# A Mamba block and a ternary MLP on one core: the residual of the first half is added by TensorE, and the low part of the MLP's input is taken out of the bank by VectorE

## The chip, the cores and the metric

The kernel runs on one core of one Trainium2 chip. The metric is the device time of one execution in microseconds (us), lower is better. Five engines work side by side, each through its own program in order, and wait for one another by semaphores: TensorE (PE; its weight loads are shown as PEld), VectorE (DVE), ScalarE (ACT), GpSimd (POOL) and SyncE (SP), which only issues DMA here.

## What is computed

The input `x` has 4 sequences of 2048 tokens with 256 features. In short:

```
y  = layernorm(x)
xp, res = split(y @ W_in.T)                    # 512 + 512 features
xc = silu(causal_conv4(xp) + conv_b)
B, C, dt = split(xc @ W_x.T); dt = softplus(dt @ W_dt.T + b_dt)
h_n(t) = exp(A_n dt) h_n(t-1) + dt B_n xc      # 16 states n for each of 512 features
x1 = x + silu(sum_n h_n C_n + D xc + res) @ W_out.T
z  = layernorm(x1)
out = x1 + mlp(z)      # silu(z w1) * (z w2) -> gelu(h1) -> gelu(h2) -> w3, ternary weights with scales
```

## The kernel before

Pass A works on 32 chunks of 256 tokens. Pass B then runs the second MLP layer (h2) and the last one (w3) over 16 blocks of 512 tokens; the change does not touch it. Between the passes lie `x1` and the first hidden layer in DRAM.

**One body of pass A.** For chunk c the recurrences of the 16 states run one after the other. For each state n: POOL makes the inputs `ub` (two buffers, L760 and L761), ACT makes the decays by an exponential for each half of the features (L1020, three PSUM banks in turn), DVE scans the two halves (L1145) into `h` (two buffers), PE turns `h` by eight 128x128 transposes in two groups of four, one for each half of the tokens (L1439, two banks), and DVE adds each turned half, times C, to `acc` (L1158). DVE's order is: scan n+1, then add n. Each group of turns waits for the scan of its state and for the add that frees its bank. ACT carries the last column of each state on (L992).

**Work between the states.** Everything else is cut into pieces that are put between these steps: the norm, projection and conv of the chunks after (stages `norm` for c+2 and `front` for c+1), the output projection of the chunk before (`post`, c-1) and the first MLP layers of the chunks c-1 to c-4 (`mlp`). The tables PE_AT, DVE_AT, ACT_AT, POOL_AT and SP_AT, written out by hand, say at which place each piece stands. PE and ACT have 32 places in a body (two for each state: PE's place 2n lies between the two groups of turns of state n, place 2n+1 behind them; ACT's place 2n between the two decays, 2n+1 behind them), DVE 48, POOL and SP 16. Places of `mlp` count on over the bodies: place 51 of PE is place 19 of the next body. The letters after a dot are the pieces of a job. On PE an f32 product of 256 columns appears as two instructions, an fp32r product or a transpose as one.

**Banks.** The jobs of PE share three PSUM banks. `count_pieces` gives each job the bank that is held to the earliest time by the estimates in `read_out`, and PE waits for the release of that bank's last job (`wait_bank`). The engine that reads a bank releases it (`take`, `freed`).

**The way from `out` to the MLP.** PE multiplies `gT` (the gate's output, turned) with `w_out` (L1390) into the bank `out`. ACT copies it to `x1_sb` (x_sb in the profile's names; L802 is the line of the helper `take`). POOL adds the input rows `x_res` (L770), which SP loaded. ACT sums the rows (L833), makes the mean (L836), the squares (L839), the log and the exponential (L844, L848); POOL normalizes to `xn2` (L779); PE turns it into the bank `yn` (L1403); ACT copies it twice, rounded to fp32r (`xT_high`, L932) and whole (`xT`); POOL takes the difference `xT_low` (L784). The first MLP products (uu, gg; L1413) take the high and the low part with the same weights, so that the result keeps f32's precision. The jobs h0 to h3 (L1427) are the next layer's, for which POOL makes the low part `act1_low` (L788). ACT's silus stand in two visits, at places 10 and 26 of a body, each between two table loads (L978, L986).

Of the kernel before, what the change touches and what calls it, by code (L numbers as in the profile page):

```python
# [24 lines left out]
F32 = mybir.dt.float32  # L25
# [14 lines left out]
def program(nc, x, w_in, conv_w, conv_b, w_x, w_dt, b_dt, a_log, d_skip, w_out,  # L40
# [26 lines left out]
    with ExitStack() as ctx:  # L67
# [80 lines left out]
        xT = sb("xT", [P, KD, T], where=a_only)  # L148
# [103 lines left out]
        sum2_ready = sem("sum2_ready")  # L252
# [6 lines left out]
        xT_low_ready = sem("xT_low_ready")  # L259
# [9 lines left out]
        def after(eng, s, value):  # L269
# [8 lines left out]
            norm={29: ('xn', 'xp0.a'), 31: ('xp0.b', 'xp1.a', 'xp1.b')},  # L278
            front={0: ('conv0.a',), 1: ('conv0.b',), 2: ('conv0.c', 'conv0.d'), 3: ('conv1.a', 'conv1.b'), 4: ('conv1.c',), 5: ('conv1.d',), 10: ('ssm.a',), 11: ('ssm.b',), 13: ('dtc',), 23: ('acc0.a', 'acc0.b', 'acc0.c'), 25: ('acc1.a', 'acc1.b', 'acc1.c')},
            post={10: ('gT0',), 13: ('gT1',), 14: ('out.a',), 16: ('out.b',), 17: ('out.c', 'out.d')},  # L280
            mlp={32: ('yn',), 51: ('uu0.a', 'uu0.b'), 52: ('uu1.a', 'uu1.b'), 54: ('uu2.a', 'uu2.b', 'uu3.a', 'uu3.b', 'gg0.a'), 57: ('gg0.b', 'gg1.a', 'gg1.b'), 59: ('gg2.a', 'gg2.b', 'gg3.a'), 61: ('gg3.b',), 71: ('h0.a', 'h0.b', 'h0.c'), 72: ('h0.d', 'h1.a'), 73: ('h1.b', 'h1.c'), 75: ('h1.d',), 78: ('h2.a', 'h2.b'), 80: ('h2.c', 'h2.d'), 82: ('h3.a',), 83: ('h3.b', 'h3.c', 'h3.d')})
        DVE_AT = dict(gated=(88, 88, 90, 93))
        ACT_AT = dict(sums=4, x1=22, sums2=24, logs=6, logs2=28, xn=31, xp=(2, 5), silu=(10, 26), ssm=16, z=18, soft=21, acc=(27, 31), gT=17, high2=40, high=(66, 66, 67, 70), z_out=(77, 80, 85, 89), a_dt=31)
        POOL_AT = dict(low2=21, x1=11, normalize=9, normalize2=17, dt=14, u=15, low=(33, 36, 34, 35))
        SP_AT = dict(x=0, x1=12, res=12, write_b=4, b=(11, 14, 1, 6), z_out=(35, 40, 41, 44))
# [10 lines left out]
        def by_dve(place):  # L296
# [3 lines left out]
                    "gT0": by_act(ACT_AT["gT"]), "gT1": by_act(ACT_AT["gT"]) + 0.1, "out": by_act(ACT_AT["x1"]), "yn": by_act(ACT_AT["high2"]) + 0.3}  # L300
# [388 lines left out]
        def _(pool):  # L689
# [75 lines left out]
            def post(c, n):  # L765
                if n == POOL_AT["x1"]:
                    wait_taken(pool, "out", c)
                    pool.wait_ge(xres_in, 16 * (c + 1))
                    rows = x1_sb[:, c % 2].rearrange("p q d -> p (q d)")
                    nc.gpsimd.tensor_tensor(rows, rows, x_res[:].rearrange("p q d -> p (q d)"), ALU.add).then_inc(x1_ready, 1)  # L770

            def mlp(c, s):
# [8 lines left out]
                if s == POOL_AT["low2"]:  # L781
                    pool.wait_ge(xT_high_ready, c + 1)
                    wait_taken(pool, "yn", c)
                    nc.gpsimd.tensor_tensor(xT_low[:], xT[:], xT_high[:].bitcast(F32), ALU.subtract).then_inc(xT_low_ready, 1)  # L784
# [5 lines left out]

            bodies(norm, front, scan, post, mlp, lambda: None, NS)
            ending(post, mlp, NS)


        @block.scalar
        def _(act):
# [29 lines left out]

            def sums2(c):
                act.wait_ge(x1_ready, c + 1)
# [3 lines left out]
                for q in range(NT):  # L832
                    last = nc.scalar.activation(xn2[:, q], x1_sb[:, c % 2, q], ACT.Copy, accum_out=row_sum2[:, q:q + 1])  # L833
# [77 lines left out]
            def post(c, n):  # L911
                if n == ACT_AT["x1"]:
                    after(act, x1_out[c % 2], 16 * (c // 2))
                    after(act, xn2_ready, c - 1)
                    take("out", c, x1_sb[:, c % 2].rearrange("p q d -> p (q d)"), bank("out", c))
# [664 lines left out]
```

## Time and profile before

| | |
|---|---|
| median of 3 runs | 2770.33 us (2767.93 to 2770.92) |
| the profiled execution | 2770.33 us, its span 2768.3 us |
| busy in the span | PE 2589.8 us (94%), PEld 2294.0 (83%), DVE 2251.8 (81%), ACT 1967.7 (71%), POOL 1770.6 (64%) |
| granted TensorE clock, mean | 0.983 of full |
| DMA | 198.74 MB, mean 72 GB/s |

The span runs from the first to the last instruction. Busy time is the union of the instructions' durations; a row's duration holds the filling and emptying of the engine's pipeline too, so for PE the distance from one start to the next says what an instruction costs among others of its kind. Pass A takes the first 2150 us or so, pass B the rest.

### The profile page before, as it was taken

What the parts mean: (1) busy time and instruction counts of PE and PEld (TensorE: products, weight loads), DVE (VectorE), ACT (ScalarE), POOL (GpSimd) and SP (SyncE); (2) the same over time, 40 slices, a digit from 0 to 9 for tenths busy, and PEclk for the clock granted to TensorE, in tenths of its full rate; (3) what the DMA queues carried; (4) which work ended last, traced back from release to release, by engine and by line L of the source; (5) the groups of instructions that cost most, each with busy time, mean ns of one, the idle gap of its engine ahead of it and who ended that gap; (6) DMA issues with size and microseconds to landing.
All of it is one profiled execution on the core that took longest, in us unless ns stands there. A gap on an engine that the chain in (4) does not pass through costs nothing.

```text
span 2768.3 us, 48558 instructions
## 1 busy us (share of the span) xinstructions
PE 2589.8 (94%) x17026; PEld 2294.0 (83%) x17026; DVE 2251.8 (81%) x2891; ACT 1967.7 (71%) x4134; POOL 1770.6 (64%) x1547
## 2 busy tenths in 40 slices
PE   6679999999999999999999999999978999999998
PEld 5558888888888888888888888888867888888887
DVE  4999999999999999999999999999971455554444
ACT  7898888888888888888888888888774322222221
POOL 3788888888888888888888888888862000000000
PEclk8899999999999999999999999999989999999999
DMA  6112112112112121121111121211131322222210
GB/s 232 43 44 73 58 59 70 58 58 66 59 62 70 62 75 61 59 70 58 59 66 59 62 70 62 74 62 59 62 115 65 122 92 77 77 91 78 92 61 32
DMA packets 130151, 198.74 MB, mean 72 GB/s; under 512 B 16368, under 2 KB 93296, under 8 KB 129904
## 3 DMA queue, kind: packets, MB, share of 16 engines
q1 hardware_dynamic: 129904, 195.57, 22.0%
q8 instruction: 140, 2.29, 0.3%
q14 instruction: 107, 0.88, 0.1%
HBM read 144.68 MB, written 50.86 MB: 71 GB/s over the span
## 4 chain that ended last, share of the span: by engine, by line
PE 65%; DVE 17%; issue 9%; ACT 6%; POOL 1%; DMA 1%; DVEq 0%; POOLq 0%; SPq 0%; ACTq 0%
PE banks L1427 17%; PE banks L1465 17%; PE banks L1439 10%; DVE h L1145 9%; PE banks L1339 7%; DVE acc L1158 5%; PE banks L1477 4%; PE banks L1390 4%; DVE silu L1130 3%; PE banks L1350 2%; PE banks L1413 2%; ACT banks L1020 2%; DMA w_again<-in_w 1%; PE banks L1381 1%; PE banks L1403 0%
## 5 line engine op out<-in xcount | busy, mean ns | idle before, releaser
L1145 DVE TENSOR_TENSOR_SCAN h<-banks,ub 128x512 f32<-128x512 f32 x1024 | 1196.3, 1205 | 47.4 <-ACT banks L1020 40.9
L761 POOL TENSOR_TENSOR ub<-u,b_row 128x1020 f32<-128x1020 f32 x512 | 1214.1, 2371 | 0.3 <-issue 0.2
L1158 DVE SCALAR_TENSOR_TENSOR acc<-banks,c_tok,acc 128x512 f32<-128x512 f32 x1024 | 717.6, 734 | 73.7 <-PE banks L1439 73.6
L1020 ACT ACTIVATE banks<-dt,neg_a 128x510 f32<-128x510 f32 x1024 | 698.6, 687 | 65.9 <-DVE h L1145 65.0
L1439 PE MATMUL banks<-ident,h 128*128 128x128 f32 x4096 | 598.5, 278 | 107.2 <-DVE acc L1158 69.6
L1439 PEld LDWEIGHTS banks<-ident,h 128*128 128x128 f32 x4096 | 479.2, 142 | 195.5 <-DVE h L1145 115.7
L1427 PE MATMUL banks<-act_high,h_rounded 128*128 128x256 f32 x2048 | 518.0, 293 | 13.0 <-POOL act_low L788 11.7
L1427 PE MATMUL banks<-act_low,h_rounded 128*128 128x256 f32 x2048 | 497.4, 282 | 0.0
L1427 PEld LDWEIGHTS banks<-act_high,h_rounded 128*128 128x128 f32 x2048 | 391.3, 191 | 19.7 <-issue 19.1
L1465 PE MATMUL banks<-act_high,h_rounded 128*128 128x512 f32 x1024 | 398.8, 389 | 0.0
L1465 PE MATMUL banks<-act_low,h_rounded 128*128 128x512 f32 x1024 | 398.7, 389 | 0.0
L1427 PEld LDWEIGHTS banks<-act_low,h_rounded 128*128 128x128 f32 x2048 | 392.0, 191 | 0.1
L1059 ACT ACTIVATE wide<-banks,scales 128x512 f32<-128x512 f32 x128 | 88.1, 688 | 409.2 <-PE banks L1465 409.2
L760 POOL TENSOR_TENSOR ub<-b_u,enter 128x4 f32<-128x4 f32 x512 | 104.8, 205 | 268.8 <-DVE h L1145 263.4
L1413 PE MATMUL banks<-xT_high,w_rounded 128*128 128x256 f32 x1024 | 266.4, 296 | 5.4 <-ACT silu L965 3.1
L1221 DVE CAST act_high<-wide 128x512 fp32r<-128x512 f32 x128 | 54.0, 422 | 264.7 <-PE banks L1477 235.7
L1339 PE MATMUL banks<-xp,conv_diag 128*128 128x256 f32 x1024 | 252.2, 379 | 2.5 <-ACT xp L802 2.4
L1413 PE MATMUL banks<-xT_low,w_rounded 128*128 128x256 f32 x1024 | 250.2, 280 | 0.0
L1465 PEld LDWEIGHTS banks<-act_high,h_rounded 128*128 128x128 f32 x1024 | 192.3, 188 | 39.9 <-issue 0.2
L1465 PEld LDWEIGHTS banks<-act_low,h_rounded 128*128 128x128 f32 x1024 | 192.3, 188 | 39.5
L1413 PEld LDWEIGHTS banks<-xT_high,w_rounded 128*128 128x128 f32 x1024 | 193.3, 189 | 8.8 <-ACT silu L965 3.9
L1339 PEld LDWEIGHTS banks<-xp,conv_diag 128*128 128x128 f32 x1024 | 179.4, 190 | 20.4 <-issue 2.9
(117 smaller groups left out, 4007.5 us busy)
## 6 DMA issues: line engine op xcount, KB each, us to landing
b_row<-b_scratch SPq DMA_DIRECT2D x128, 512.0 KB, 4.0
z_scratch<-z_out SPq DMA_DIRECT2D x128, 256.0 KB, 2.1
zl<-z_scratch SPq DMA_DIRECT2D x32, 1024.0 KB, 8.0
x_sb<-in_x SPq DMA_DIRECT2D x32, 256.0 KB, 4.3
x_res<-in_x SPq DMA_DIRECT2D x32, 256.0 KB, 3.4
h_full<-in_h SPq DMA_DIRECT2D x2, 4096.0 KB, 17.9
x_scratch<-x_sb SPq DMA_DIRECT2D x32, 256.0 KB, 2.9
xr<-x_scratch SPq DMA_DIRECT2D x16, 512.0 KB, 4.8
```

The source lines that it names most:

```text
L760: nc.gpsimd.tensor_tensor(ub[:, n % 2, :, 0], b_u[:, n], enter[:, n], ALU.add).then_inc(ub_ready, 1)
L761: nc.gpsimd.tensor_tensor(ub[:, n % 2, :, 1:], u[:, :, 1:], b_row[:, n // QUARTER % 2, n % QUARTER:n % QUARTER + 1, 1:].to_broadcast([P, E ...
L1020: nc.scalar.activation(decay_half(k)[:, :, 1:], dt[:, par, 2 * i:2 * i + 2, 1:], ACT.Exp, scale=neg_a[:, n:n + 1]).then_inc(decay_ready, 1)
L1145: nc.vector.tensor_tensor_scan(h[:, n % 2, 2 * i:2 * i + 2].rearrange("p e t -> p (e t)"), banks[:, k % DECAYS, :], ub[:, n % 2, 2 * i:2 * ...
L1158: nc.vector.scalar_tensor_tensor(out=acc[:, par, q], in0=turned[q], scalar=c_tok[:, par, q, n:n + 1], in1=acc[:, par, q], op0=ALU.mult, op ...
L1339: last = nc.tensor.matmul(into[:, i * T:(i + 1) * T], conv_diag[:, e, tap], xp[:, e, tap:tap + T], start=(tap == 0), stop=(tap == TAPS - 1))
L1390: last = nc.tensor.matmul(into[:, q * DIM:(q + 1) * DIM], gT[:, e, q * P:(q + 1) * P], w_out_sb[:, e], start=(e == 0), stop=(e == ET - 1))
L1413: last = nc.tensor.matmul(into[:, i * T:(i + 1) * T], weights[:, d, o * P:(o + 1) * P], rows[:, d], start=(d == 0 and rows is xT_high), st ...
L1427: last = nc.tensor.matmul(into[:, i * T:(i + 1) * T], rounded["h1"][:, k, o * P:(o + 1) * P], rows[:, c % 2, k], start=(k == 0 and rows is ...
L1439: last = nc.tensor.transpose(turned[q][:, e * P:(e + 1) * P], h[:, n % 2, e, q * P:(q + 1) * P], ident[:])
L1465: last = nc.tensor.matmul(into, rounded["h2"][:, k, o * P:(o + 1) * P], part[:, k], start=(k + i == 0), stop=(k == KH - 1 and i == 1))
L1477: last = nc.tensor.matmul(into[:, i * DIM:(i + 1) * DIM], part[:, k, q * P:(q + 1) * P], rounded["w3"][:, k], start=(k == 0 and part is ac ...
```

## The change

The residual: POOL's add of `x_res` and the summing copies of ACT go. PE begins `out` with a product of the identity and `x_res` in each half of the tokens, and ACT's `add_rows` copies `x1` out of the bank with the sums as accumulator output. `out.a` and `out.c` now hold the identity's product and one of the four with `w_out`, `out.b` and `out.d` the other three.

The low part: ACT's copy `xT` and the buffer go; DVE takes the difference from the bank `yn`, behind the add of state 2, and releases the bank.

The tables: nearly every place in PE_AT, ACT_AT, POOL_AT and SP_AT is another.

```diff
@@ tables
         PE_AT = dict(
-            norm={29: ('xn', 'xp0.a'), 31: ('xp0.b', 'xp1.a', 'xp1.b')},
-            front={0: ('conv0.a',), 1: ('conv0.b',), 2: ('conv0.c', 'conv0.d'), 3: ('conv1.a', 'conv1.b'), 4: ('conv1.c',), 5: ('conv1.d',), 10: ('ssm.a',), 11: ('ssm.b',), 13: ('dtc',), 23: ('acc0.a', 'acc0.b', 'acc0.c'), 25: ('acc1.a', 'acc1.b', 'acc1.c')},
-            post={10: ('gT0',), 13: ('gT1',), 14: ('out.a',), 16: ('out.b',), 17: ('out.c', 'out.d')},
-            mlp={32: ('yn',), 51: ('uu0.a', 'uu0.b'), 52: ('uu1.a', 'uu1.b'), 54: ('uu2.a', 'uu2.b', 'uu3.a', 'uu3.b', 'gg0.a'), 57: ('gg0.b', 'gg1.a', 'gg1.b'), 59: ('gg2.a', 'gg2.b', 'gg3.a'), 61: ('gg3.b',), 71: ('h0.a', 'h0.b', 'h0.c'), 72: ('h0.d', 'h1.a'), 73: ('h1.b', 'h1.c'), 75: ('h1.d',), 78: ('h2.a', 'h2.b'), 80: ('h2.c', 'h2.d'), 82: ('h3.a',), 83: ('h3.b', 'h3.c', 'h3.d')})
-        DVE_AT = dict(gated=(88, 88, 90, 93))
-        ACT_AT = dict(sums=4, x1=22, sums2=24, logs=6, logs2=28, xn=31, xp=(2, 5), silu=(10, 26), ssm=16, z=18, soft=21, acc=(27, 31), gT=17, high2=40, high=(66, 66, 67, 70), z_out=(77, 80, 85, 89), a_dt=31)
-        POOL_AT = dict(low2=21, x1=11, normalize=9, normalize2=17, dt=14, u=15, low=(33, 36, 34, 35))
-        SP_AT = dict(x=0, x1=12, res=12, write_b=4, b=(11, 14, 1, 6), z_out=(35, 40, 41, 44))
+            norm={28: ('xn',), 29: ('xp0.a', 'xp0.b'), 30: ('xp1.a',), 31: ('xp1.b',)},
+            front={0: ('conv0.a',), 2: ('conv0.b', 'conv0.c'), 3: ('conv0.d', 'conv1.a'), 5: ('conv1.b', 'conv1.c', 'conv1.d'), 11: ('ssm.a', 'ssm.b'), 13: ('dtc',), 23: ('acc0.a', 'acc0.b', 'acc0.c'), 25: ('acc1.a', 'acc1.b'), 26: ('acc1.c',)},
+            post={12: ('gT0',), 13: ('gT1',), 14: ('out.a',), 15: ('out.b',), 17: ('out.c', 'out.d')},
+            mlp={32: ('yn',), 51: ('uu0.a',), 52: ('uu0.b', 'uu1.a'), 53: ('uu1.b',), 54: ('uu2.a', 'uu2.b', 'uu3.a', 'uu3.b', 'gg0.a'), 57: ('gg0.b', 'gg1.a'), 58: ('gg1.b',), 59: ('gg2.a', 'gg2.b', 'gg3.a'), 61: ('gg3.b',), 71: ('h0.a', 'h0.b', 'h0.c', 'h0.d'), 72: ('h1.a',), 73: ('h1.b',), 74: ('h1.c', 'h1.d'), 79: ('h2.a',), 80: ('h2.b', 'h2.c', 'h2.d'), 81: ('h3.a',), 83: ('h3.b', 'h3.c', 'h3.d')})
+        DVE_AT = dict(low2=56, gated=(87, 88, 89, 93))
+        ACT_AT = dict(sums=5, x1=23, sums2=24, logs=5, logs2=24, xn=31, xp=(0, 1), silu=(10, 26), ssm=16, z=17, soft=21, acc=(28, 30), gT=17, high2=35, high=(61, 64, 66, 67), z_out=(78, 80, 84, 89), a_dt=31)
+        POOL_AT = dict(normalize=4, normalize2=13, dt=13, u=15, low=(33, 36, 34, 35))
+        SP_AT = dict(x=0, x1=14, res=15, write_b=4, b=(14, 14, 1, 6), z_out=(35, 36, 42, 43))
...
-"yn": by_act(ACT_AT["high2"]) + 0.3}
+"yn": by_dve(DVE_AT["low2"])}
@@ POOL
-                if n == POOL_AT["x1"]:
-                    wait_taken(pool, "out", c)
-                    pool.wait_ge(xres_in, 16 * (c + 1))
-                    rows = x1_sb[:, c % 2].rearrange("p q d -> p (q d)")
-                    nc.gpsimd.tensor_tensor(rows, rows, x_res[:].rearrange("p q d -> p (q d)"), ALU.add).then_inc(x1_ready, 1)
...
-                if s == POOL_AT["low2"]:
-                    pool.wait_ge(xT_high_ready, c + 1)
-                    wait_taken(pool, "yn", c)
-                    nc.gpsimd.tensor_tensor(xT_low[:], xT[:], xT_high[:].bitcast(F32), ALU.subtract).then_inc(xT_low_ready, 1)
@@ ACT
+            def add_rows(c):
+                wait_full(act, "out", c)
+                after(act, x1_out[c % 2], 16 * (c // 2))
+                after(act, xn2_ready, c - 1)
+                for q in range(NT):
+                    last = nc.scalar.activation(x1_sb[:, c % 2, q], bank("out", c)[:, q * DIM:(q + 1) * DIM], ACT.Copy, accum_out=row_sum2[:, q:q + 1])
+                last.then_inc(freed("out", c), 1)
+
             def sums2(c):
-                act.wait_ge(x1_ready, c + 1)
+                wait_taken(act, "out", c)
+                act.sem_inc(x1_ready, 1)
                 after(act, xn2_ready, c)
                 if c >= 1:
                     wait_full(act, "yn", c - 1)
-                for q in range(NT):
-                    last = nc.scalar.activation(xn2[:, q], x1_sb[:, c % 2, q], ACT.Copy, accum_out=row_sum2[:, q:q + 1])
-                last.then_inc(sum2_ready, 1)
-                act.wait_ge(sum2_ready, c + 1)
...
                 if n == ACT_AT["x1"]:
-                    after(act, x1_out[c % 2], 16 * (c // 2))
-                    after(act, xn2_ready, c - 1)
-                    take("out", c, x1_sb[:, c % 2].rearrange("p q d -> p (q d)"), bank("out", c))
+                    add_rows(c)
...
                 if s == ACT_AT["high2"]:
                     wait_full(act, "yn", c)
-                    after(act, xT_low_ready, c)
                     nc.scalar.activation(xT_high[:].rearrange("p k t -> p (k t)"), bank("yn", c), ACT.Copy).then_inc(xT_high_ready, 1)
-                    take("yn", c, xT[:].rearrange("p k t -> p (k t)"), bank("yn", c))
@@ DVE
+                if s == DVE_AT["low2"]:
+                    dve.wait_ge(xT_high_ready, c + 1)
+                    nc.vector.tensor_tensor(xT_low[:].rearrange("p k t -> p (k t)"), bank("yn", c), xT_high[:].rearrange("p k t -> p (k t)").bitcast(F32),
+                                            ALU.subtract).then_inc(freed("yn", c), 1)
@@ PE
                         if part == "a":
                             for j in range(2):
                                 wait_taken(pe, f"gT{j}", c)
-                        for e in range(ET // 2 * (quarter % 2), ET // 2 * (quarter % 2 + 1)):
+                            pe.wait_ge(xres_in, 16 * (c + 1))
+                        if quarter % 2 == 0:
+                            nc.tensor.matmul(into[:, q * DIM:(q + 1) * DIM], ident[:], x_res[:, q], start=True, stop=False)
+                        for e in (range(0, 1), range(1, ET))[quarter % 2]:
                             last = nc.tensor.matmul(into[:, q * DIM:(q + 1) * DIM], gT[:, e, q * P:(q + 1) * P], w_out_sb[:, e],
-                                                    start=(e == 0), stop=(e == ET - 1))
+                                                    start=False, stop=(e == ET - 1))
...
-                        pe.wait_ge(xT_low_ready, c + 1)
+                        wait_taken(pe, "yn", c)
```

## Rows read from the trace of the kernel before

**Rows 1.** The page: the chain that ended last, shares by engine.
```profile
PE 65%; DVE 17%; issue 9%; ACT 6%; POOL 1%; DMA 1%; DVEq 0%; POOLq 0%; SPq 0%; ACTq 0%
```

**Rows 2.** Timeline of DVE in body 15: start, duration, idle before.
```profile
994.64 4.55 DVE L1145 TENSOR_TENSOR_SCAN h<-banks,ub 128x512 f32<-128x512 f32 x4
...
1013.12 1.23 DVE L1145 TENSOR_TENSOR_SCAN h<-banks,ub 128x512 f32<-128x512 f32 x1 [0.86 <-ACT banks L1020]
...
1026.06 0.75 DVE L1158 SCALAR_TENSOR_TENSOR acc<-banks,c_tok,acc 128x512 f32<-128x512 f32 x1 [0.44 <-PE banks L1439]
...
1037.40 0.75 DVE L1158 SCALAR_TENSOR_TENSOR acc<-banks,c_tok,acc 128x512 f32<-128x512 f32 x1 [1.19 <-PE banks L1439]
1038.78 0.75 DVE L1158 SCALAR_TENSOR_TENSOR acc<-banks,c_tok,acc 128x512 f32<-128x512 f32 x1 [0.63 <-PE banks L1439]
...
1043.00 2.39 DVE L1145 TENSOR_TENSOR_SCAN h<-banks,ub 128x512 f32<-128x512 f32 x2
...
1058.14 4.55 DVE L1145 TENSOR_TENSOR_SCAN h<-banks,ub 128x512 f32<-128x512 f32 x4
```

**Rows 3.** The scan's line over the whole span: durations, first and last start.
```profile
L1145 DVE TENSOR_TENSOR_SCAN h<-banks,ub x1024: 1189/1207/1226, 40.3 to 2080.8; 128x512 f32<-128x512 f32 x171
```

**Rows 4.** Windows: busy us of PE, PEld, DVE, ACT, POOL; clock, DMA.
```profile
994.60:1058.10 63.50, 61.24 (x438) 54.95 (x437) 60.38 (x73) 54.67 (x120) 55.31 (x49) 1.00 0.20 64
1044.20:1058.10 13.90, 13.06 (x92) 11.14 (x91) 13.90 (x22) 8.65 (x21) 13.69 (x13) 1.00 0.19 57
```

**Rows 5.** The chain in order of time, around body 15.
```profile
1022.22 0.63 PE banks L1439 x4
1022.85 1.88 PE banks L1427 x16
1024.73 0.86 PE banks L1390 x4
1025.59 0.87 PE banks L1439 x8
```

**Rows 6.** Timeline of ACT in body 15.
```profile
1031.60 0.65 ACT L802 ACTIVATE x_sb<-banks 128x512 f32<-128x512 f32 x1
1032.08 0.75 ACT L1020 ACTIVATE banks<-dt,neg_a 128x510 f32<-128x510 f32 x1
1032.77 0.30 ACT L992 ACTIVATE carry<-h,keep 128x4 f32<-128x4 f32 x1
...
1033.65 0.42 ACT L833 ACTIVATE xn<-x_sb 128x256 f32<-128x256 f32 x1
...
1034.59 0.20 ACT L836 ACTIVATE minus_mean<-row_sum 128x2 f32<-128x2 f32 x1
...
1043.44 0.69 ACT L1020 ACTIVATE banks<-dt,neg_a 128x510 f32<-128x510 f32 x1
```

**Rows 7.** Groups by line.
```profile
L770 POOL TENSOR_TENSOR x_sb<-x_sb,x_res 128x512 f32<-128x512 f32 x32 | 41.4, 1295 | 41.2 <-ACT x_sb L802 41.2
L784 POOL TENSOR_TENSOR xT_low<-xT,xT_high 128x512 fp32r<-128x512 f32 x32 | 41.4, 1294 | 0.0
...
L1229 DVE TENSOR_TENSOR prod_e<-banks,s_row 128x512 f32<-128x512 f32 x32 | 22.0, 687 | 7.9 <-PE banks L1477 7.4
...
L844 ACT ACTIVATE log_var<-row_square,eps 128x2 f32<-128x2 f32 x32 | 9.1, 284 | 0.0
...
L848 ACT ACTIVATE rstd<-log_var 128x2 f32<-128x2 f32 x32 | 6.1, 190 | 0.0
```

**Rows 8.** Timeline of PE at the end of body 15.
```profile
1054.44 1.10 PE L1321 MATMUL banks<-xnT,w_in_sb 128*128 128x256 f32 x4 [0.78 <-ACT xnT L802]
...
1056.67 2.75 PE L1321 MATMUL banks<-xnT,w_in_sb 128*128 128x256 f32 x12
1060.52 0.66 PE L1439 MATMUL banks<-ident,h 128*128 128x128 f32 x4 [1.10 <-DVE h L1145]
```

**Rows 9.** Timeline of PE near the end of pass A.
```profile
2123.23 0.55 PE L1427 MATMUL banks<-act_high,h_rounded 128*128 128x256 f32 x1 [3.04 <-POOL act_low L788]
```

More of the change, by code:

```diff
@@ L147, in program @@
         xn2 = sb("xn2", [P, NT, DIM], where=a_only)
-        xT = sb("xT", [P, KD, T], where=a_only)
         xT_high = sb("xT_high", [P, KD, T], F32R, where=a_only)
@@ L250, in program @@
         x1_out = [sem(f"x1_out{n}") for n in range(2)]
-        sum2_ready = sem("sum2_ready")
         stats2_ready = sem("stats2_ready")
@@ L258, in program @@
         xT_high_ready = sem("xT_high_ready")
-        xT_low_ready = sem("xT_low_ready")
         act1_high_ready = sem("act1_high_ready")
@@ L299, in program @@
         read_out = {"xn": by_act(ACT_AT["xn"]), "ssm": by_act(ACT_AT["ssm"]), "dtc": by_act(ACT_AT["z"]) + 1.0,
-                    "gT0": by_act(ACT_AT["gT"]), "gT1": by_act(ACT_AT["gT"]) + 0.1, "out": by_act(ACT_AT["x1"]), "yn": by_act(ACT_AT["high2"]) + 0.3}
+                    "gT0": by_act(ACT_AT["gT"]), "gT1": by_act(ACT_AT["gT"]) + 0.1, "out": by_act(ACT_AT["x1"]), "yn": by_dve(DVE_AT["low2"])}
         for j in range(2):
@@ L763, in scan @@
                     between(n)
-            def post(c, n):
-                if n == POOL_AT["x1"]:
-                    wait_taken(pool, "out", c)
-                    pool.wait_ge(xres_in, 16 * (c + 1))
-                    rows = x1_sb[:, c % 2].rearrange("p q d -> p (q d)")
-                    nc.gpsimd.tensor_tensor(rows, rows, x_res[:].rearrange("p q d -> p (q d)"), ALU.add).then_inc(x1_ready, 1)
             def mlp(c, s):
@@ L789, in mlp @@
                                             ALU.subtract).then_inc(act1_ready, 1)
-            bodies(norm, front, scan, post, mlp, lambda: None, NS)
-            ending(post, mlp, NS)
+            nothing = lambda c, n: None
+            bodies(norm, front, scan, nothing, mlp, lambda: None, NS)
+            ending(nothing, mlp, NS)
         @block.scalar
```

## The prediction, made before the change was run

> **What bounds the kernel now.** I read the page first, then the busy time of the engines in one chunk, the chain that ended last in order of time, the timelines of ScalarE (ACT), VectorE (DVE) and TensorE (PE) in that chunk, the groups by line, and the waits. The page's chain is mostly PE, then DVE [rows 1]. That is an average over two very different passes, so I took one chunk out of the steady scan: chunk body 15, whose first scan of a state starts at 994.64. The next one's starts at 1058.14 [rows 2], so this body is 63.5 us long. The scans run from 40.3 to 2080.8 [rows 3], nearly 32 bodies: 63.8 us on average, so one body stands for all. In it PE is busy for 61.2 us and DVE for 60.4 us [rows 4]: two engines within 4% of the period, so the period is set by how their work interleaves.
>
> The chain in time says who hands over to whom [rows 5]: DVE scans state 0, PE follows, and at 1022.22 PE starts the turn of state 7 as soon as DVE has added state 6. From there PE never waits until the projections of the next chunk. ACT meanwhile has its own unbroken run: from taking `out` at 1031.60 to the exponential at 1043.44 no row shows an idle [rows 6]. That exponential (state 13, second half) is only just in time: DVE's scan pair of that state takes 2.39 instead of 2.33 us [rows 2], so it waits 0.06 us for ACT. After it DVE is busy for 13.90 of 13.90 us until the next body [rows 4]. So the body's end is the date of that exponential plus 13.9 us of DVE work, and PE's path reaches DVE at nearly the same date: DVE last waits for PE just before, 0.63 us at 1038.78 [rows 2]. DVE's other waits in the body are 0.86 (for ACT, behind the table loads and silu of the conv), 0.44 and 1.19 (for PE).
>
> **The change, part by part.**
>
> The residual moves to PE. Two products of the identity with `x_res` (128x256 f32) come in, and POOL's add goes (1.30 us, [rows 7]). PE's price: the four `out` instructions of 1024.73, which are two such products, take 0.86 us [rows 5]. So PE gets 0.86 us a chunk. It lies in the stretch in which PE has no idle, so I count it whole. (The fp32r products are cheaper: 16 in 1.88, 0.12 us each; at that price the two would be 0.23.)
>
> The Trainium skill (VectorE: DVE Perf Modes, the section on the TRN2 errata) prices a matmul at 6 + N cycles at 2.4 GHz, 0.11 us for 256 columns. FP8 and Floating Point Precision, TensorE Precision Notes, has true FP32 go through the array four times. The row of 0.86 us for two agrees with the second; by the first alone the path through PE would be 0.64 us a chunk shorter, a rival below.
>
> PE's order changes too, and this matters more. Before, `out.d` follows h2 (32 fp32r products) and four groups of turns from 1022.22. After, `h3.a` (place 81, step 17) stands ahead of `out.c` and `out.d`. From 1022.22 to the end of `out.d` PE then has: four turns of four (8 take 0.87, so 1.74), h2 and h3.a (40 products at 1.88/16, so 4.70), `out` with the residual (20 instructions at 0.86/4, so 4.30) [rows 5]. Sum 10.74: `out.d` is issued by 1032.96 and lands some 0.15 later, 1033.1. Is PE at 1022.22 on time? Up to there I walked the places: the subtraction added to DVE, h0.d and h1.d moved and gT0 moved two places, and PE again has to wait for DVE's add of state 6, so it starts within 0.1 us of before.
>
> ACT. It loses a 128x512 copy for `xT`, the two summing copies (0.94 us from 1033.65 to the mean at 1034.59) and the plain take of `out` (0.48 us from 1031.60 to the next start), and gains `add_rows`, two summing copies out of PSUM [rows 6]. I price these at 0.94 too, as the rows that they resemble. `logs2` and its exponential move ahead of the gate's silu: 0.28 and 0.19 us [rows 7]. The dt work (`z`) moves one place up and waits some 0.2 us for PE. Before, ACT stood at the carry at 1032.77; without the take it is 0.48 earlier, with the wait 0.2 later: it comes to `add_rows` at about 1032.5, and now waits for PE: it starts at 1033.1. Behind it wait the exponentials of states 12 and 13, the squares, and the table load with eight silus: for those silus PE waits (its banks), for the exponentials DVE. The sum: 1033.13, + 0.94 (`add_rows`), + 0.88 (carry and exponential, which stood ahead of the sums, 1032.77 to 1033.65), + 9.54 (from the mean at 1034.59 to the end of the exponential, 1044.13), + 0.47 (log, exp) = 1044.96. Before it was 1044.13. That is **+0.83 us a body**, and DVE's 13.9 us behind it do not shrink: its gates move (87, 88, 89, 93) but their number stays.
>
> DVE. It gains `xT_low` out of the bank: 0.69 us, as the product out of a bank of 128x512 in L1229 [rows 7]. It stands after the add of state 2, three steps ahead of the 0.86 us wait for ACT [rows 2]. ACT's date there comes from DVE's scan of state 3, which stands ahead of the new instruction; so it is no later than before. So the 0.69 is covered, and I count 0. If that cover is gone it costs 0.69. Queued behind it are all later scans and adds, for which PE and ACT wait. The release of the `yn` bank (h0 uses it next, some 0.3 us later by my walk) comes with it.
>
> POOL loses 2.59 us (the two 1.29 us operations of [rows 7]) and `xn2` moves to step 13, where POOL waited for DVE. POOL's waits are for DVE, so I count 0. SP: `store_x1` and `load_res` fall behind `read_b` at step 14, the stores of z to steps 3, 4, 10, 11. Each blocked SP until its bank was taken already; what follows (b rows, x1, the residual) still has over 10 us. 0. The banks come in another order; the closest calls I found are gg1.a behind the take of acc0 and gg3.a behind that of acc1, both with about 0.5 us left.
>
> The projections move: before, three of four pieces (12 instructions, 2.75 us) stand behind the last turn of a body, where PE has to wait for DVE's first scan anyway, and it waits 1.10 [rows 8]. After, only one (4 instructions) stands there. 8 x 0.216 = 1.7 us of work goes ahead of the turn and PE idles that much more at the boundary. Ahead of the turn DVE is the late one by then, and the wait for `xnT` (0.78, [rows 8]) is filled. I count 0, and up to 0.5 for the range.
>
> The end of the pass. Once, without scans around it, the way from `out` to `xT_low` is shorter: POOL's two operations go, and `xn2` no longer stands between the lows for which PE waits 3.04 [rows 9]. I estimate -1.6 us, from -3 to 0.
>
> The sum: 31 bodies have an `out` chain: 31 x 0.83 = 25.7, less 1.6. The profiled execution took 2770.33 us (span 2768.3), which is also the median of the runs: 2770.33 + 24.1 = 2794.4, **2794**. Bounds for this case: if ACT hides its part and only PE's path counts, PE is 0.86 later, less the 0.3 to 0.4 that DVE has in hand at state 11, 0.5 a body: 2783. If the boundary costs 0.5 too: 1.3 a body, 2809.
>
> **The rivals.** What a measurement of this kernel can tell from no change is about 0.2%, 5.5 us.
>
> Faster. ACT and POOL are relieved, the new order spreads PE's work, and DVE's waits shrink. In favour: DVE waits 3.1 us a body [rows 2], and three of the four waits are for PE, which the tables rearrange. Floor: PE busy 61.24 + 0.86 = 62.1, 1.4 below 63.5: 2770 - 43 = 2727. With half of DVE's waits gone: 63.5 + 0.69 - 1.55 = 62.64, 2743. It decides if the turns of states 8 to 11 come more than 0.7 us earlier than the walk says. Against: in that stretch PE is busy throughout and gets more work.
>
> No change. ACT is not late for `add_rows`, because PE delivers `out.d` by 1032.5: then 1032.5 + 0.94 + 0.88 + 9.54 + 0.47 = 1044.33, +0.20 a body, 2775. This needs PE 0.6 us faster than the rows say.
>
> The same by another way: the f32 products with the identity cost what an fp32r product does, 0.23 for the two in place of 0.86. Then `out.d` comes 0.63 us earlier, and the body gets +0.2 as well: 2775. The row of 1024.73 speaks against it. The Trainium skill (VectorE: DVE Perf Modes, the section on the TRN2 errata) would bring it about with its 6 + N cycles.
>
> Slower still. Both additions lie on the path: 0.86 + 0.69 = 1.55 a body, 31 x 1.55 = 48: 2818. It decides if the wait of 0.86 for ACT moves with the subtraction, that is if ACT too waits for DVE there, or if `yn`'s late release holds h0.
>
> **How the numbers follow.** My case 0.60; slower still 0.12; no change 0.13 (0.02 of it through a cheap product); faster 0.15. The range 2757 to 2815 leaves out most of the faster case and the end of the slowest. The likeliest case's own range is 2783 to 2809. Slower by over 0.2%: 0.72; within: 0.13; faster: 0.15.
>
> **What would show it.** Scan of state 0 to the next: 64.3 us in place of 63.5. PE's new identity rows: four instructions a chunk, 0.86 together. ACT waits for PE before `add_rows`, about 0.6. DVE's wait at state 5 falls from 0.86 to about 0.2, and `xT_low` takes about 0.69 on DVE. DVE waits for ACT at state 13, 0.3 or more. PE's idle at the body's start grows from 1.1 to over 2. I am wrong if PE gets to state 7 much earlier or later than before, or if the wait at state 13 is not there.

## The result, and the profile after

| | before | after |
|---|---|---|
| median, side by side on one chip | 2769.66 us (2767.93 to 2770.92, 4 runs) | 2812.53 us (2811.05 to 2813.61, 4 runs) |
| span of the profiled execution | 2768.3 us | 2810.7 us |
| granted TensorE clock, mean | 0.983 | 0.974 |

The ratio is 1.0154, with a 95% interval of 1.0137 to 1.0173: 42.9 us slower, where 24 were forecast. The page of the kernel after, its busy times and its row of the clock:

```profile
PE 2619.4 (93%) x17154; PEld 2338.5 (83%) x17154; DVE 2284.3 (81%) x2923; ACT 1947.2 (69%) x4070; POOL 1696.1 (60%) x1483
...
PEclk8889999999999999999999999999988999999999
```

PE is busy for 29.6 us more, and the mean clock is lower by 0.009.

**Where the 43 us lie.** The scans' line, after, for [rows 3]:

```profile
L1137 DVE TENSOR_TENSOR_SCAN h<-banks,ub x1024: 1191/1209/1225, 40.0 to 2124.3; 128x512 f32<-128x512 f32 x171
```

The last scan starts 43.5 us later (2124.3 against 2080.8), and everything behind it takes about 1 us less: the pass of the scans holds the whole loss. I took the length of each body from the starts of these rows (every 32nd scan). Bodies are counted from 0, so that the one at 994.64 in the kernel before is body 15. Before, bodies 3 to 30 are all 63.51 us long, within 0.02. After, they come in two kinds:

```
64.28 64.28 64.28 ...  16 of 28 bodies, mean 64.30
65.62 65.73 65.69 ...  12 of 28 bodies, mean 65.68
```

The timeline of DVE, after, shows one of each side by side: the body from 950.28 takes 64.28 us, the next one 65.72.

```profile
950.28 4.55 DVE L1137 TENSOR_TENSOR_SCAN h<-banks,ub 128x512 f32<-128x512 f32 x4
...
1014.56 4.55 DVE L1137 TENSOR_TENSOR_SCAN h<-banks,ub 128x512 f32<-128x512 f32 x4
...
1080.28 4.55 DVE L1137 TENSOR_TENSOR_SCAN h<-banks,ub 128x512 f32<-128x512 f32 x4
```

So the 43.5 us are 28 x 0.80 = 22.3 that every body pays, 12 x 1.38 = 16.5 that twelve of them pay on top, and 4.9 in the first three bodies and the last (262.3 us together before, 267.2 after), less 0.2 by which the first scan starts earlier.

**What the long bodies have.** The windows of the kernel after: the two bodies, and then the stretch right behind the first turn of each. Columns: window, its length, busy us of PE, PEld, DVE, ACT and POOL with their instructions, granted clock, share of the DMA engines, GB/s.

```profile
950.30:1014.60 64.30, 61.46 (x441) 55.80 (x440) 61.48 (x75) 54.05 (x117) 53.06 (x47) 1.00 0.21 63
1014.60:1080.30 65.70, 63.27 (x441) 57.23 (x440) 61.43 (x75) 54.05 (x117) 53.01 (x47) 0.97 0.20 62
952.70:956.00 3.30, 2.73 (x20) 2.37 (x21) 3.30 (x4) 3.03 (x7) 3.30 (x3) 1.00 0.00 0
1017.00:1020.40 3.40, 3.40 (x13) 2.94 (x14) 2.75 (x3) 2.47 (x6) 3.40 (x3) 0.53 0.00 0
```

Both bodies hold 441 instructions of PE, and ACT, DVE and POOL do the same work in them to within 0.05 us. Only PE's busy time differs, by 1.81 (12 such bodies hold 21.7 of the 29.6 us of the page), and the granted clock: 0.53 in the stretch behind 1017.00, thus nearly all of it at the lower of the two levels, 1.2 GHz, where the same place in the undisturbed body (952.70) has 1.00, the level of 2.4 GHz. The timeline of PE, after, at the start of the undisturbed body:

```profile
952.66 0.65 PE L1434 MATMUL banks<-ident,h 128*128 128x128 f32 x4 [2.22 <-DVE h L1137]
953.15 0.60 PE L1398 MATMUL banks<-ident,xn 128*128 128x128 f32 x4
953.59 1.03 PE L1331 MATMUL banks<-xp,conv_diag 128*128 128x256 f32 x4
```

and at the start of the long one:

```profile
1013.69 1.03 PE L1313 MATMUL banks<-xnT,w_in_sb 128*128 128x256 f32 x4
1016.94 0.90 PE L1434 MATMUL banks<-ident,h 128*128 128x128 f32 x4 [2.22 <-DVE h L1137]
1017.63 1.06 PE L1398 MATMUL banks<-ident,xn 128*128 128x128 f32 x4
1018.49 1.92 PE L1331 MATMUL banks<-xp,conv_diag 128*128 128x256 f32 x4
```

The same instructions, in the same order, behind the same idle of 2.22 us: 1.03 us for the conv's four in the one, 1.92 in the other. In that stretch DVE scans state after state and needs a turn from PE for each, so the delay reaches it: it is busy for 2.75 of 3.40 us there, and for all 3.30 in the undisturbed body. That idle was 1.10 before [rows 8]; only one piece of the projections (the row of 1013.69) stands behind the last turn now, where three stood.

**The 0.80 that every body pays.** The timeline of ACT, after, in the undisturbed body, for [rows 6]:

```profile
985.37 0.60 ACT L789 ACTIVATE z_out<-banks 128x512 f32<-128x512 f32 x1 [0.50 <-PE banks L1422]
...
988.85 0.38 ACT L819 ACTIVATE x_sb<-banks 128x256 f32<-128x256 f32 x1
989.13 0.19 ACT L819 ACTIVATION_READ_ACCUMULATOR x_sb<-banks 128x1 f32 x1
989.22 0.38 ACT L819 ACTIVATE x_sb<-banks 128x256 f32<-128x256 f32 x1
989.49 0.20 ACT L819 ACTIVATION_READ_ACCUMULATOR x_sb<-banks 128x1 f32 x1
...
999.75 0.69 ACT L1008 ACTIVATE banks<-dt,neg_a 128x510 f32<-128x510 f32 x1
```

The exponential of state 13, second half, starts 49.47 us after its body; before it was 1043.44 - 994.64 = 48.80 [rows 2, 6]: 0.67 later. From its start to the next body are 14.81 us, and 14.70 before: 0.11 more. This body is 64.28 long, 0.78 more than before. ACT waits 0.50 for PE, but at the take of a finished job (`z_out`) two places before `add_rows`; ahead of `add_rows` (988.85) no row shows an idle. DVE, for [rows 2], starts its two scans of state 13 at 48.89 us of its body, where before it was 1043.00 - 994.64 = 48.36, so it is itself 0.53 later by then:

```profile
999.17 2.52 DVE L1137 TENSOR_TENSOR_SCAN h<-banks,ub 128x512 f32<-128x512 f32 x2
```

The new rows by line, and two rows of PE's timeline that show the price of one product with the identity (two instructions, 0.43 us from start to start):

```profile
L1383 PE MATMUL banks<-x_res,ident 128*128 128x256 f32 x128 | 38.4, 382 | 2.5 <-ACT gT L789 2.5
...
L1112 DVE TENSOR_TENSOR xT_low<-banks,xT_high 128x512 fp32r<-128x512 f32 x32 | 21.7, 678 | 1.9 <-ACT xT_high L921 1.9
```

```profile
986.49 0.59 PE L1383 MATMUL banks<-x_res,ident 128*128 128x256 f32 x2
986.92 1.89 PE L1385 MATMUL banks<-w_out_sb,gT 128*128 128x256 f32 x8
```

### The profile page after: what moved, and what is told of

It is laid out like the page before. It is cut to its first block and busy times, and to the rows that moved or that the text cites. A ratio compares the mean times of both kernels' runs of the same rounds, so it can differ in the third digit from the quotient of the medians.

```text
span 2810.7 us, 48687 instructions
## 1 busy us (share of the span) xinstructions
PE 2619.4 (93%) x17154; PEld 2338.5 (83%) x17154; DVE 2284.3 (81%) x2923; ACT 1947.2 (69%) x4070; POOL 1696.1 (60%) x1483
## 3 DMA queue, kind: packets, MB, share of 16 engines
q1 hardware_dynamic: 129904, 195.57, 21.7%
## 5 line engine op out<-in xcount | busy, mean ns | idle before, releaser
L1434 PE MATMUL banks<-ident,h 128*128 128x128 f32 x4096 | 613.5, 280 | 149.8 <-DVE acc L1150 75.1
L1434 PEld LDWEIGHTS banks<-ident,h 128*128 128x128 f32 x4096 | 489.5, 144 | 240.4 <-DVE h L1137 165.8
L1331 PEld LDWEIGHTS banks<-xp,conv_diag 128*128 128x128 f32 x1024 | 191.2, 197 | 22.5
```

Source lines behind the costliest of these rows:

```text
L1331: last = nc.tensor.matmul(into[:, i * T:(i + 1) * T], conv_diag[:, e, tap], xp[:, e, tap:tap + T], start=(tap == 0), stop=(tap == TAPS - 1))
L1434: last = nc.tensor.transpose(turned[q][:, e * P:(e + 1) * P], h[:, n % 2, e, q * P:(q + 1) * P], ident[:])
```

## The experiments

Each kernel ran beside the kernel before, whose median was 2769.5 to 2771.1 us in these rounds; the ratio is to that. "Undisturbed" and "half clock" count bodies 3 to 30, by the starts of the scans and the granted clock behind each start. e4 and e5 leave the residual out of `x1`. "Idle" is PE's idle ahead of the first turn of a body.

| kernel | us (range) | ratio (95%) | undisturbed: number, us | half clock: number, us | idle |
|---|---|---|---|---|---|
| before | 2769.7 | | 28, 63.51 | 0 | 1.10 |
| after | 2812.5 | 1.0154 (1.0137 to 1.0173) | 16, 64.30 | 12, 65.68 | 2.22 |
| e1 | 2808.2 (2806.2 to 2811.0) | 1.0135 (1.0119 to 1.0152) | 28, 64.65 | 0 | 1.36 |
| e2 | 2792.8 (2792.0 to 2794.3) | 1.0080 (1.0063 to 1.0096) | 28, 64.28 | 0 | 1.09 |
| e3 | 2811.3 (2809.8 to 2812.5) | 1.0145 (1.0129 to 1.0162) | 2, 63.61 | 26, 64.97 | 2.22 |
| e4 | 2811.5 (2809.6 to 2813.1) | 1.0148 (1.0131 to 1.0164) | 4, 63.74 | 24, 65.07 | 2.22 |
| e5 | 2776.7 (2771.3 to 2778.8) | 1.0020 (1.0010 to 1.0030) | 28, 63.71 | 0 | 1.10 |
| e6 | 2793.1 (2792.4 to 2794.1) | 1.0080 (1.0063 to 1.0097) | 28, 64.28 | 0 | 1.10 |
| e7 | 2791.5 (2791.1 to 2792.0) | 1.0076 (1.0059 to 1.0093) | 28, 64.31 | 0 | 1.09 |
| e8 | 2770.5 (2767.2 to 2771.7) | 1.000 (0.999 to 1.001) | 28, 63.52 | 0 | 1.10 |
| e9 | 2774.9 (2772.2 to 2777.2) | 1.0017 (1.0007 to 1.0026) | 28, 63.63 | 0 | 1.36 |
| e10 | 2792.0 (2791.4 to 2793.7) | 1.0079 (1.0064 to 1.0094) | 28, 64.31 | 0 | 1.09 |
| e11 | 2762.5 (2759.3 to 2764.1) | 0.9970 (0.9959 to 0.9981) | 28, 63.27 | 0 | 1.10 |
| e12 | 2762.7 (2758.7 to 2764.0) | 0.9968 (0.9955 to 0.9980) | 28, 63.26 | 0 | 1.1 |

(Body 30 of before and of most kernels without half clock has a short stretch at the lower clock, 0.8 to 3.0 us, in its last part, and is counted as undisturbed: in before it is 63.51 long like the rest.)

**e1: the kernel after, with the gap filled by work that is of no use.** The last piece of the projection is computed twice into the same place.

```diff
-                        for d in range(KD):
+                        for again in range(2 if job == 'xp1' and i == 1 else 1):
+                          for d in range(KD):
```

> The kernel after, but PE computes the last projection piece (xp1.b, place 31) twice, into the same bank; the output is the same. PE gets 0.86 us more work a chunk, all of it where it idles at the start of a body (2.2 us before the turn of state 0). Theory clock (the long bodies of the kernel after, 65.7 in place of 64.3 us, 13 of 30, come from the idle, behind which the granted clock falls to half for some 3 us): the idle falls to about 1.4, no body has the half clock, every body is 64.3, and the kernel is FASTER with more work: about 2794. Theory work (PE is the bound, the clock is a by-product of long bodies): 2812 or up to 31 x 0.86 = 27 slower, 2840, with the long bodies still there.

It came out 4 us below after, with 0.86 us more of PE's work in each body. The idle ahead of the first turn is 1.36 us, and no body is at half clock. That is 14 us more than I expected, for each body is 64.65 long and not 64.30: the projection is done later, and in this order ACT takes it at once. ACT waits 2.20 us for PE at that take in place of 1.33, and DVE then 0.23 for ACT, 2.55 us into the body. 12 x 1.38 = 16.5 were won and 28 x 0.35 = 9.8 lost, and 3.2 in the first three bodies and the last; by that the gain would be 3.5, and 4.3 were measured.

**e2: after, with before's row of the norm.** One row of PE's table, and with it the places at which ACT takes the projections.

```diff
-            norm={28: ('xn',), 29: ('xp0.a', 'xp0.b'), 30: ('xp1.a',), 31: ('xp1.b',)},
+            norm={29: ('xn', 'xp0.a'), 31: ('xp0.b', 'xp1.a', 'xp1.b')},
-        ACT_AT = dict(... xp=(0, 1), ...)
+        ACT_AT = dict(... xp=(2, 5), ...)
```

> The kernel after with the norm row of PE_AT (xn and xp0.a at 29, the three other pieces at 31) and ACT's xp=(2, 5) of the kernel before. Theory clock: the idle before the first turn is back at about 1.1, no half clock behind it, bodies of 64.3: about 2794, or 0.3 us a body more if xp1 comes late. Theory work: the long bodies stay, 2812.

2792.8 us: 19.7 us of the 42.9 are gone, and what stays is the forecast sum (2794). All 28 bodies are undisturbed. The timeline of PE in e2, at the start of a body:

```profile
1004.11 2.76 PE L1313 MATMUL banks<-xnT,w_in_sb 128*128 128x256 f32 x12
1007.96 0.66 PE L1434 MATMUL banks<-ident,h 128*128 128x128 f32 x4 [1.09 <-DVE h L1137]
```

**e3: before, with after's row of the norm, and nothing else.**

```diff
-            norm={29: ('xn', 'xp0.a'), 31: ('xp0.b', 'xp1.a', 'xp1.b')},
+            norm={28: ('xn',), 29: ('xp0.a', 'xp0.b'), 30: ('xp1.a',), 31: ('xp1.b',)},
```

> The kernel before with the norm row of PE_AT of the kernel after and nothing else: one projection piece at place 31 in place of three. Theory clock: the idle before the first turn grows from 1.1 to over 2 and some bodies get the half clock behind it and are 1.4 us longer: about 2785 to 2792, with the other bodies near 63.5. Theory that the idle is harmless by itself (as the prediction had it): every body near 63.5, 2770, up to 0.5 us a body more: 2785.

This one row of one table, with no instruction added or taken away, costs 2811.3 - 2769.7 = 41.6 us, 19 us above the upper end of what I expected. The undisturbed bodies are only 0.11 longer than before's, but 26 of 28 are at half clock. The timeline of PE in e3:

```profile
1078.10 1.03 PE L1321 MATMUL banks<-xnT,w_in_sb 128*128 128x256 f32 x4
1081.35 0.66 PE L1439 MATMUL banks<-ident,h 128*128 128x128 f32 x4 [2.22 <-DVE h L1145]
1081.84 0.86 PE L1403 MATMUL banks<-ident,xn 128*128 128x128 f32 x4
1082.50 1.91 PE L1339 MATMUL banks<-xp,conv_diag 128*128 128x256 f32 x4
```

and its windows, ahead of the idle and behind it:

```profile
1076.30:1079.10 2.80, 2.77 (x16) 2.22 (x16) 2.78 (x6) 2.08 (x5) 2.80 (x2) 1.00 0.00 0
1081.30:1084.70 3.40, 3.35 (x15) 2.87 (x16) 2.86 (x3) 3.33 (x13) 3.33 (x3) 0.61 0.01 2
```

The clock is whole up to the idle and falls behind it, within the transposes of 1081.84.

**e9: e3, with the work of no use from e1.** e3 against e9 differ in these 0.86 us of work for PE alone.

> The kernel of e3_before_light31 (the kernel before with one projection piece behind the last turn; 26 of 28 steady bodies with the half clock, 2811) with xp1.b computed twice at place 31, as in e1; the output is the same. Theory clock: the idle falls from 2.2 to about 1.4, no half clock, bodies of 63.6 to 64.0: 2772 to 2785, about 30 us faster with 0.86 us a body more work. Theory that e3's long bodies come from the place of the projections itself: 2811 or more.

More work for an engine that is busy for 94% of the span, and 36.4 us less: 2774.9 against 2811.3. The timeline of PE in e9, and its window for the same place:

```profile
1060.07 1.89 PE L1322 MATMUL banks<-xnT,w_in_sb 128*128 128x256 f32 x8
1063.32 0.66 PE L1440 MATMUL banks<-ident,h 128*128 128x128 f32 x4 [1.36 <-DVE h L1145]
1063.81 0.60 PE L1404 MATMUL banks<-ident,xn 128*128 128x128 f32 x4
1064.25 1.03 PE L1340 MATMUL banks<-xp,conv_diag 128*128 128x256 f32 x4
```

```profile
1063.30:1066.70 3.40, 3.38 (x23) 3.07 (x24) 3.40 (x4) 3.33 (x13) 3.35 (x3) 1.00 0.01 2
```

23 instructions in these 3.4 us, where e3 got 15 through. DVE's scan decides when the first turn can start in both; what changed is what PE did just before. That rules out that the place of the projection or its banks cost the time, as a rival to the clock.

**e4 and e5: the residual's two products left out, of after and of e2.**

```diff
-                        if quarter % 2 == 0:
-                            nc.tensor.matmul(into[:, q * DIM:(q + 1) * DIM], ident[:], x_res[:, q], start=True, stop=False)
...
-                                                    start=False, stop=(e == ET - 1))
+                                                    start=(e == 0), stop=(e == ET - 1))
```

> The kernel after without the two products of the identity with x_res, so the residual is left out of x1. Sum of the prediction: out.d comes 0.86 earlier, the wait of ACT for PE (0.5) goes, and the undisturbed bodies go from 64.3 to about 63.7. The long bodies (half clock) stay, as the idle at the start stays: 2812 - 31 x 0.6 = about 2793. Rival (the products are hidden, the order of the pieces costs the time): 2808 or more.

> The kernel of e2_norm_back (no body with the half clock, all 64.27) without the two identity products, so the residual is left out of x1. If the additions of e2 and e4 hold: every body near 63.7, no half clock, about 2775. If the order of the pieces and not the products costs the 0.76 us a body: 2790 or more.

e4 takes 2811.5 us and so gives back almost nothing of after's 2812.5. Alone, that would say that the residual is free. The bodies say otherwise: undisturbed they are 63.74 long, 0.56 less than after's. But 24 of them are at half clock and not 12, and the two cancel: 28 x 0.56 = 15.7 less, and 24 x 1.33 - 12 x 1.38 = 15.4 more. e5, where no body falls, shows the price without that: e2 less e5 is 16.1 us, 0.57 a body.

**e6: e2, with `h3.a` moved back to its place before.**

```diff
-81: ('h3.a',), 83:
+82: ('h3.a',), 83:
```

> The kernel of e2_norm_back with h3.a at place 82 in place of 81, so behind out.d and not in front of it. Theory of the prediction (ACT waits for out.d): out.d comes 0.93 earlier, the wait goes, bodies 64.27 - 0.5: about 2777. Theory from the trace after (ACT waits 0.5 us for the last piece of h2 in place 16 and comes late to add_rows by itself; PE has the same work up to state 10): bodies stay at 64.3, 2793.

2793.1 against 2792.8, and bodies of 64.28 in both. The order of `h3.a` and `out.d` sets nothing; ACT's wait (0.53 here) stands at `z_out` as before the edit.

**e7, e8, e10: the parts of the change on before's tables.** e7 has the residual on PE, `add_rows` in the place of the take and no add on POOL; e8 has `xT_low` on DVE at place 56 and neither `xT` nor POOL's difference; e10 has both. The code is that of the change, the tables those of before, but for the places that the parts need:

```diff
# e7, e10
-                    take("out", c, x1_sb[:, c % 2].rearrange("p q d -> p (q d)"), bank("out", c))
+                    add_rows(c)
# e8, e10
-        DVE_AT = dict(gated=(88, 88, 90, 93))
+        DVE_AT = dict(low2=56, gated=(88, 88, 90, 93))
```

> The kernel before with its own tables, and of the change only the residual: two identity products on PE, add_rows and sums2 of the kernel after on ACT (place 22), POOL's add gone. xT and POOL's difference stay. PE has 0.86 us more in the stretch without idle, ACT's run is 0.2 longer: bodies 63.5 + 0.5 to 0.86, about 2786 to 2797. Theory that the products are hidden: 2770.

> The kernel before with its own tables, and of the change only the low part: DVE takes it out of the bank yn behind the add of state 2, ACT's copy xT and POOL's difference go. The prediction has its 0.69 us covered by DVE's wait of 0.86 at state 5: bodies 63.5, 2770. If it is not covered: 64.2, 2792.

> The kernel before with its own tables and both changes of the work, the residual (e7) and the low part (e8). If the parts add up (0.80 and 0.00 a body), bodies of 64.3, no half clock, 2791, so that all of the rest to the kernel after (21 us) is the tables'. If both press on the same slack: 64.5 to 65, up to 2815.

e7 costs 0.80 us a body and e10 0.80 as well; e8 costs 0.01. So all that the new work costs is the residual's, 22 us, and the 20.5 us between e10 and after are the tables'. The timeline of ACT in e7, where the residual meets before's order:

```profile
1041.86 0.38 ACT L828 ACTIVATE x_sb<-banks 128x256 f32<-128x256 f32 x1 [0.52 <-PE banks L1392]
```

In this order ACT does wait for PE ahead of `add_rows`, by about what was forecast for the kernel after. But this is not what makes the body longer. The timeline of DVE in e7, in the same body:

```profile
1004.23 4.56 DVE L1144 TENSOR_TENSOR_SCAN h<-banks,ub 128x512 f32<-128x512 f32 x4
...
1039.71 0.75 DVE L1157 SCALAR_TENSOR_TENSOR acc<-banks,c_tok,acc 128x512 f32<-128x512 f32 x1 [0.40 <-PE banks L1441]
...
1043.69 0.75 DVE L1157 SCALAR_TENSOR_TENSOR acc<-banks,c_tok,acc 128x512 f32<-128x512 f32 x1 [0.34 <-PE banks L1441]
...
1053.46 2.33 DVE L1144 TENSOR_TENSOR_SCAN h<-banks,ub 128x512 f32<-128x512 f32 x2
```

The last row is state 13. It starts 49.23 us into the body, 0.87 later than before, and takes 2.33, so DVE does not wait for ACT there at all. What is new against [rows 2] are the waits of 0.40 and 0.34 for PE's turns, which stand behind the identity's products. So in e7 the price of the residual reaches DVE through PE's turns and not through ACT.

The timeline of DVE in e8, its waits in a body:

```profile
1012.49 1.22 DVE L1143 TENSOR_TENSOR_SCAN h<-banks,ub 128x512 f32<-128x512 f32 x1 [0.26 <-ACT banks L1014]
1025.43 0.75 DVE L1156 SCALAR_TENSOR_TENSOR acc<-banks,c_tok,acc 128x512 f32<-128x512 f32 x1 [0.44 <-PE banks L1437]
1036.77 0.75 DVE L1156 SCALAR_TENSOR_TENSOR acc<-banks,c_tok,acc 128x512 f32<-128x512 f32 x1 [1.19 <-PE banks L1437]
1038.15 0.75 DVE L1156 SCALAR_TENSOR_TENSOR acc<-banks,c_tok,acc 128x512 f32<-128x512 f32 x1 [0.63 <-PE banks L1437]
```

Held against [rows 2], the wait of 0.86 is 0.26 and the other three are unchanged: 0.6 us of DVE's 0.68 went into a wait that was there.

**e11 and e12: before, and e8, with five pieces moved to fit the waits.** PE's `h2.a` goes one place up so that the turns of state 7 get less in front of them, `uu1` and `gg0.a` one place down, and ACT's mean and logarithm go behind the exponentials.

```diff
-52: ('uu1.a', 'uu1.b'), 54: ('uu2.a', 'uu2.b', 'uu3.a', 'uu3.b', 'gg0.a'), 57:
+53: ('uu1.a', 'uu1.b'), 54: ('uu2.a', 'uu2.b', 'uu3.a', 'uu3.b'), 55: ('gg0.a',), 57:
-78: ('h2.a', 'h2.b')
+77: ('h2.a',), 78: ('h2.b',)
-sums2=24, logs=6, logs2=28
+sums2=29, logs=6, logs2=30
```

> A try for a faster kernel: the work of the kernel before, with five entries of its tables moved. h2.a from place 14 to 13 (PE idles 0.46 before the turn of state 7), uu1 from 20 to 21 and gg0.a from 22 to 23 (DVE waits 1.19 and 0.63 for the turns of state 10), ACT's sums2 from 24 to 29 and logs2 from 28 to 30 (2.1 us out of ACT's unbroken run into its idle behind the silus). Worked out from the rows: 0.8 us a body less, 62.7, about 2746. If the path is another: 2765 to 2775.

> The same moves in the kernel of e8_before_low (DVE takes the low part out of the bank). If DVE's wait at state 5 still covers the 0.69 us: as e11. If the shorter path of PE makes DVE the bound there: 0.1 to 0.4 us a body more than e11.

Both beat the two kernels of the case: 2762.5 and 2762.7, 0.3% below before and 50 us below after. The bodies are 63.27 and 63.26. That is a gain of 7 us where I had expected 24. The timeline of ACT in e11 and then that of DVE show why:

```profile
1018.20 0.60 ACT L802 ACTIVATE gT<-banks 128x512 f32<-128x512 f32 x1 [0.69 <-PE banks L1381]
...
1031.02 0.69 ACT L1020 ACTIVATE banks<-dt,neg_a 128x510 f32<-128x510 f32 x1 [0.64 <-DVE h L1145]
```

```profile
1009.07 1.22 DVE L1145 TENSOR_TENSOR_SCAN h<-banks,ub 128x512 f32<-128x512 f32 x1 [0.87 <-ACT banks L1020]
...
1033.29 1.41 DVE L1158 SCALAR_TENSOR_TENSOR acc<-banks,c_tok,acc 128x512 f32<-128x512 f32 x2 [1.19 <-PE banks L1439]
1039.86 1.22 DVE L1145 TENSOR_TENSOR_SCAN h<-banks,ub 128x512 f32<-128x512 f32 x1 [0.48 <-ACT banks L1020]
```

Of the two waits of 1.19 and 0.63 [rows 2] only the second is gone, and ACT now waits for PE at `gT`, behind the `h2.a` that was moved up, and comes late to a later scan instead (0.48). The low part on DVE adds nothing to this and takes nothing from it.

## Why the prediction came out as it did

**The direction, and the size of what the work costs: right, the second in part by luck.** "Scan of state 0 to the next: 64.3 us in place of 63.5" is what the 16 undisturbed bodies of after show (64.30), and e2, e7 and e10 in all 28 (64.28 to 64.31). Where no body falls to half clock, in e2, e6, e7 and e10, 2791.5 to 2793.1 us stand against the forecast 2794. That the size came out by another path than the forecast's is told below.

**The residual's products at 0.86: right.** L1383 has 382 ns a row and L1385, the `w_out` products next to it, 379: the identity with f32 costs what any f32 product does, 0.43 us from start to start (986.49 to 986.92), twice a chunk. So the cheap product falls as a rival, and with it the 6 + N cycles of the Trainium skill (VectorE: DVE Perf Modes, the section on the TRN2 errata) as a price for f32. The four passes for FP32 of the Trainium skill (FP8 and Floating Point Precision, TensorE Precision Notes) agree with the 0.43.

**The step that failed: "I count 0, and up to 0.5 for the range", for the projections moved ahead of the last turn.** The place was right, and so was its sign in the profile: PE's idle grew from 1.1 to 2.22, as forecast ("over 2"; the growth is 1.1, and not the 1.7 of the working). But I priced the idle as idle, time in which PE had nothing to do anyway. The runs showed that the granted clock can be at 1.2 GHz behind it, in the stretch where DVE needs a turn for each state at once. This costs 1.38 us in a body where it happens, almost three times my bound, and nothing where it does not. In after that is 12 x 1.38 = 16.5 us; in e3, where it is the only edit, 26 x 1.36 = 35 of 41.6. It is most of the 18 us between forecast and result, and it took the time past the 2809 that I gave as the end of my own case. That 2812.5 is still inside the range, up to 2815, is luck: that end was there for a rival with `xT_low` on the path, and not for the clock. The prediction had read the clock only as a mean of the page (0.983) and as 1.00 in the windows of one body [rows 4], and asked nowhere what would follow from longer idle.

The Trainium skill (TensorE: Matmul & The Clock Gate, HAM oscillation — how this bites in real kernels) tells of a kernel in which PE waits in each turn of its loop and falls back to the half clock each time, and pays for that over and over. These traces agree in kind, with two differences that they show: the wait is for VectorE's scan and not for a DMA, and it comes back in 12, 24 or 26 bodies of 28 (after, e4, e3) and not in all.

**"PE's order changes too, and this matters more": wrong, and so is most of the path through ACT.** The dates of the walk were good: PE starts the turn of state 7 27.58 us into the body in both kernels (1022.22 - 994.64, and 977.86 - 950.28), and `add_rows` starts 38.57 us into it (988.85), where the walk has 1033.13 - 994.64 = 38.49. But `h3.a` ahead of `out.d` was to make ACT wait 0.6 ahead of `add_rows`; the wait is 0.50 and stands at `z_out`, behind the last piece of h2, and e6 puts `h3.a` back without any effect. `add_rows` takes 0.73 us (988.85 to 989.58) where I counted 0.94, and the exponential of state 13 is 0.67 late and not 0.83.

Nor is it this exponential that carries the price into DVE. DVE comes to state 13 0.53 later by itself, through its waits for PE's turns, and in e7 it does not wait for ACT there at all. The two products cost PE 0.86 us in a stretch in which it has no idle, and the turns behind them are late by as much; that is my own bound "only PE's path counts", for which I took 0.5, since I gave DVE 0.3 to 0.4 in hand (its 2783 is 2784 by the sum), and which measures 0.80 in e7. So +0.83 was a right size by way of a wrong path. Without the two products (e5) the bodies are still 63.71 long and before's 63.51. In e5 the pair of scans of state 13 takes 2.58 us in place of 2.33, so that this last 0.2 is where ACT's lateness does show; which of its moves makes it, no run took apart.

**xT_low at 0: right.** It takes 0.68 on DVE (0.69 forecast) and e8 measures 0.01 us a body; the wait at state 5 falls from 0.86 to 0.26 in e8 and to two of 0.09 and 0.08 in after.

**DVE's wait for ACT at state 13: not as forecast.** I asked for 0.3 or more there, and had said that I was wrong if the wait was missing. In after no more than 0.2 is left (the pair of scans takes 2.52 us, against 2.33 without a wait), for DVE's waits further ahead (0.72, 0.54, 0.50 and 0.63, all for PE) hold most of the delay by then. In e7 the wait is gone altogether.

**The end of the pass: -1.6 forecast, -0.8 measured** (89.98 us from the end of the last scan to the first product of pass B before, 89.16 after). The first three bodies and the last one together cost 4.9 us where four times 0.83 is 3.3; the granted clock is at its lower level for much of them in both kernels, and I did not take that apart.

**The rivals.** Faster: DVE's waits are 2.8 us of the undisturbed body (64.30 - 61.48), against 3.1 before, but the work that DVE gained (0.6 of it, by e8) went into them, so the new order took nothing more away. Slower still, at 2818 (2817 with the 1.6 of the pass's end, which its sum leaves out), came nearest by its number, and its mechanism is refuted: it needed `xT_low` on the path, which e8 measures at nothing.

## What to carry to other kernels

Before filler work is moved away from a wait that cannot be avoided on the busiest engine, look at the granted clock behind that wait, and not only at whether the work fits elsewhere: the idle is not free if PE comes out of it at half its clock. Take the length of every repeat of the loop from the starts of one row; two kinds of repeats with the same instructions point to the clock, and a mean over them hides both that and, as in e4, a gain that it eats. When a change is new work and a new order at once, run each on the other's ground (e10 and e2) before anything else. And a body that is longer by the right amount does not yet show the path: look in the barest experiment (e7) for the waits that are new.

## What the runs showed of the hardware that was not expected

- PE's idle of 2.22 us ahead of the first turn, in a stream that is otherwise almost unbroken, was followed by the half clock in 12 of 28 bodies (after), 26 of 28 (e3) and 24 of 28 (e4). In the eleven kernels with an idle of 1.09 to 1.36 us at that place it was in none. Each time cost 1.33 to 1.38 us of the body.
- Which bodies fall differs between kernels with the same idle. In after it is every second or third; in e3 all but two, 11 bodies apart. In e3's trace the moment of the fall moves ahead from body to body, from 3.38 us behind the first scan in body 12 to 2.24 in body 21; body 22 has no fall, and body 23 begins at 3.37 again. So how many bodies fall also hangs on how this moment drifts against the body, and the 41.6 us of e3 and the 16.5 of after come from the same idle. No experiment varied it by itself.
- 0.86 us of useless products in each body made a kernel 36.4 us faster (e3 to e9): the idle went from 2.22 to 1.36 us, and no body had the half clock any more.
